# Attention rows spread by DMA through scratch memory in place of selection matmuls

### What does this kernel compute?

```python
Q, K, V = proj(Wq, bq), proj(Wk, bk), proj(Wv, bv)       # 16 heads of 8 features
K_sample = K[:, :, sample_idx, :]                        # 35 sampled positions
QK_s = jnp.einsum('bhld,bhsd->bhls', Q, K_sample) * scale
M = QK_s.max(axis=-1) - QK_s.mean(axis=-1)
_, top_idx = jax.lax.top_k(M, U)                         # 25 of 64 queries
scores = jnp.einsum('bhud,bhld->bhul', Q_red, K) * scale
out_red = jnp.einsum('bhul,bhld->bhud', jax.nn.softmax(scores, axis=-1), V)
out = broadcast(V.mean(axis=2, keepdims=True))           # for the queries not chosen
out = out.at[bi, hi, top_idx].set(out_red)
x = layernorm(x + out @ Wo + bo)
```

### What was edited?

The items that spread queries and keys, and the selection matrices, are gone. SyncE stores the four tensors of parts (`qhi`, `qlo`, `khi`, `klo`) in scratch memory, waits for these stores, and reads them back in twelve DMAs that place them in the rows of `QS` and `KS`. The value means of a chunk are now one matmul with one row for each sequence; these rows go through scratch memory too and are read back over 64 rows each into `att`. The first scores of a body wait for the spread rows of its chunk. The host permutes the columns of the query and key weights, so that the rows of one DMA lie together, and the key projections leave out one column that nobody reads.

```diff
--- before.py
+++ after.py
@@ -68,12 +68,12 @@
 SLOTS = [
     ["A xT", "F mT", "A xS"],
     ["A q", "A k0"],
-    ["A v", "A k1"],
-    ["A sq0", "A sq1", "F sel"],
-    ["A sq2", "A sq3", "A sk00", "A sk01"],
-    ["F aT", "A sk10", "F y", "A sk11"],
-    ["A sk20", "A sk21", "A sk30"],
-    ["A vm", "A sk31", "F x1T"],
+    ["A k1", "A v"],
+    ["F sel", "A vm"],
+    [],
+    ["F aT", "F y"],
+    [],
+    ["F x1T"],
 ]
 
 
@@ -150,16 +150,16 @@
         hot, cnt = sb("hot", [P, NS]), sb("cnt", [P, 1])
         SELW = NS + 2
         selbd = sb("selbd", [P, 2, SELW])
-        rep = sb("rep", [P, 4, 4, P], F16)
         xin = sb("xin", [P, 2, TC, D])
         xb = sb("xb", [P, 2, TC, D])
         xT = sb("xT", [P, BC, KW])
         qhi, qlo = sb("qhi", [P, BC, L], F16), sb("qlo", [P, BC, L], F16)
-        khi, klo = sb("khi", [P, BC, KW], F16), sb("klo", [P, BC, KW], F16)
+        khi, klo = sb("khi", [P, BC, SW], F16), sb("klo", [P, BC, SW], F16)
         QS = sb("QS", [P, 2, 4, BC, L], F16)
         KS = sb("KS", [P, 2, 4, BC, SW], F16)
         VB = sb("VB", [P, 2, BC, H // 2, 2 * (HD + 1)])
         att = sb("att", [P, 2, TC, D])
+        vmean = sb("vmean", [BC, D])
         nmax, smax = sb("nmax", [P, 2, 8]), sb("smax", [P, 2, 8])
         PR = sb("PR", [P, 2, 8, L])
         PT = sb("PT", [P, 2, 4, P])
@@ -195,6 +195,9 @@
         filled = [sem(f"spare{i}_filled") for i in range(2)]
         emptied = [sem(f"spare{i}_emptied") for i in range(2)]
         hi_made = sem("high_parts_made")
+        parts_stored = sem("query_and_key_parts_stored")
+        q_spread, k_spread = sem("query_rows_spread"), sem("key_rows_spread")
+        vm_stored, vm_spread = sem("value_means_stored"), sem("value_means_spread")
         scored = sem("scores_filled")
         scores_read = sem("scores_read")
         shifted = sem("scores_shifted")
@@ -232,14 +235,53 @@
                     src = x[bass.ds(BC * c, BC)].rearrange("(t b) l d -> b l t d", b=2)
                     sp.dma_start(xin[L * b2:L * b2 + L, par], src[b2]).then_inc(x_loaded[par], 16)
 
+            def spread_parts(c):
+
+                m, par = c + 1, (c + 1) % 2
+                wait(sp, q_spread, 128 * (m - 1))
+                wait(sp, k_spread, 64 * (m - 1))
+                sp.wait_ge(hi_made, 3 * m + 1)
+                sp.dma_start(k.q_parts[par, :, 0], qhi[:].rearrange("p b l -> p (b l)")).then_inc(parts_stored, 16)
+                b, n = spare_bank(c, "A q")
+                sp.wait_ge(emptied[b], n)
+                sp.dma_start(k.q_parts[par, :, 1], qlo[:].rearrange("p b l -> p (b l)")).then_inc(parts_stored, 16)
+                sp.wait_ge(hi_made, 3 * m + 3)
+                sp.dma_start(k.k_parts[par, :, 0], khi[:].rearrange("p b l -> p (b l)")).then_inc(parts_stored, 16)
+                for name in ("A k0", "A k1"):
+                    b, n = spare_bank(c, name)
+                    sp.wait_ge(emptied[b], n)
+                sp.dma_start(k.k_parts[par, :, 1], klo[:].rearrange("p b l -> p (b l)")).then_inc(parts_stored, 16)
+                wait(sp, scored, UNITS * c)
+                sp.wait_ge(parts_stored, 64 * m + 64)
+                for j in range(4):
+                    for part in range(2):
+                        rows = slice(32 * j + 16 * part, 32 * j + 16 * part + 16)
+                        src = k.q_parts[par, j, part].rearrange("(a d t) n -> a d (t n)", a=1, t=4)
+                        sp.dma_start(QS[rows, par].rearrange("p t b l -> p (t b l)"),
+                                     src.to_broadcast([2, HD, 4 * BC * L])).then_inc(q_spread, 16)
+                    rows = slice(32 * j, 32 * j + 32)
+                    src = k.k_parts[par, j].rearrange("(a r) (d t) n -> a (r d) (t n)", a=1, t=4)
+                    sp.dma_start(KS[rows, par].rearrange("p t b l -> p (t b l)"),
+                                 src.to_broadcast([2, 2 * HD, 4 * BC * SW])).then_inc(k_spread, 16)
+                b, n = spare_bank(c, "A vm")
+                sp.wait_ge(emptied[b], n)
+                sp.dma_start(k.vm_rows[par], vmean[:]).then_inc(vm_stored, 16)
+                if c >= 1:
+                    b, n = spare_bank(c, "F aT")
+                    sp.wait_ge(filled[b], n)
+                sp.wait_ge(vm_stored, 16 * m + 16)
+                wait(sp, vm_spread, 32 * m)
+                for b2 in range(2):
+                    src = k.vm_rows[par].rearrange("(t b) d -> b t d", b=2)
+                    sp.dma_start(att[L * b2:L * b2 + L, par], src[b2].partition_broadcast(L)).then_inc(vm_spread, 16)
+
             load(0, 0)
             load(1, 1)
-            for pair in range((NCH - 2) // 2):
-
-                sp.wait_ge(xb_made, 2 * pair + 1)
-                load(2 * pair + 2, 0)
-                sp.wait_ge(xb_made, 2 * pair + 2)
-                load(2 * pair + 3, 1)
+            for c in range(-1, NCH - 1):
+                if c + 3 < NCH:
+                    sp.wait_ge(xb_made, c + 2)
+                    load(c + 3, (c + 3) % 2)
+                spread_parts(c)
 
         @block.gpsimd
         def _(pool):
@@ -248,23 +290,15 @@
             pool.wait_ge(consts, 1)
             pool.iota(lrow[L:P], pattern=[[0, 1]], base=0, channel_multiplier=1).then_inc(consts, 1)
             pool.wait_ge(consts, 2)
-            pool.memset(rep[:], 0.0).then_inc(consts, 1)
             pool.memset(selbd[:], 0.0).then_inc(consts, 1)
             pool.memset(VB[:], 0.0).then_inc(consts, 1)
             pool.memset(top0[:], BIG).then_inc(consts, 1)
             pool.memset(rstd[:], 0.0).then_inc(x1_kept, 1)
-            pool.wait_ge(consts, 6)
+            pool.wait_ge(consts, 5)
             for half in range(2):
 
                 pool.memset(VB[L * half:L * half + L, :, :, :, (HD + 1) * half + HD], 1.0).then_inc(consts, 1)
-                pool.wait_ge(consts, 7 + half)
-            for kind, (k0, k1) in enumerate(((0, 1), (2, 3), (0, 2), (1, 3))):
-                for t in range(4):
-                    v = rep[:, kind, t].rearrange("p (j k d) -> p j k d", j=4, k=4)[:, :, k0:k1 + 1:k1 - k0, :]
-                    pool.affine_select(out=v, in_=v, compare_op=ALU.not_equal, fill=1.0, base=-HD * t,
-                                       pattern=[[-32, 4], [0, 2], [-1, HD]], channel_multiplier=1
-                                       ).then_inc(consts, 1)
-
+                pool.wait_ge(consts, 6 + half)
             def body(c, par, scores, prepare, finish):
                 n = 1 - par
                 if finish:
...
@@ -328,8 +362,7 @@
                         last = pe.matmul(bank[:], Wqs[:], xT[:, :, 0:L], start=True, stop=True)
                     elif name in ("A k0", "A k1"):
                         h = int(name[-1])
-                        last = pe.matmul(bank[:, 0:4 * KW], Wk[:],
-                                         xT[:, 4 * h:4 * h + 4, :].rearrange("p b s -> p (b s)"),
+                        last = pe.matmul(bank[:, 0:4 * SW], Wk[:], xT[:, 4 * h:4 * h + 4, 0:SW],
                                          start=True, stop=True)
                     elif name == "A v":
                         wvh = Wv[:].rearrange("p (a b d) -> p a b d", b=2, d=HD)
@@ -338,23 +371,7 @@
                                 last = pe.matmul(bank[L * hh:L * hh + L, L * n:L * n + L], xT[:, n, 0:L],
                                                  wvh[:, :, hh, :], start=True, stop=True)
                     elif name == "A vm":
-                        for n in range(BC):
-                            mean = xT[:, n, KW - 1:KW].to_broadcast([P, L])
-                            last = pe.matmul(bank[L * (n % 2):L * (n % 2) + L, P * (n // 2):P * (n // 2) + P],
-                                             mean, Wv[:], start=True, stop=True)
-                    elif name[:4] == "A sq":
-                        t = int(name[4])
-                        kept("A q")
-                        pe.matmul(bank[:], rep[:, 0, t], qhi[:].rearrange("p b l -> p (b l)"), start=True, stop=False)
-                        last = pe.matmul(bank[:], rep[:, 1, t], qlo[:].rearrange("p b l -> p (b l)"),
-                                         start=False, stop=True)
-                    elif name[:4] == "A sk":
-                        t, h = int(name[4]), int(name[5])
-                        kept("A k1")
-                        pe.matmul(bank[:, 0:4 * SW], rep[:, 2, t], khi[:, 4 * h:4 * h + 4, 0:SW],
-                                  start=True, stop=False)
-                        last = pe.matmul(bank[:, 0:4 * SW], rep[:, 3, t], klo[:, 4 * h:4 * h + 4, 0:SW],
-                                         start=False, stop=True)
+                        last = pe.matmul(bank[0:BC, 0:D], xT[:, :, KW - 1], Wv[:], start=True, stop=True)
                     elif name == "F mT":
                         pe.wait_ge(scores_read, UNITS * c)
                         last = pe.matmul(bank[0:TC * H, 0:P], M[:, prv], ident[:], start=True, stop=True)
@@ -381,12 +398,8 @@
```

(34 more changed lines are left out.)

### What does the profiler show before the change?

How to read it: one execution, slowest core, us unless ns; L and a number is a source line. 1 busy time by engine, 2 the same in 40 slices (tenths; PEclk the granted TensorE clock), 3 DMA queues, 4 the chain that set the end, 5 groups by cost and what they waited for, 6 DMA issues and landing times. The chain is left out here.

```text
span 1463.4 us, 27314 instructions
## 1 busy us (share of the span) xinstructions
PE 1255.9 (86%) x9815; PEld 911.6 (62%) x9842; DVE 1118.1 (76%) x2739; ACT 842.4 (58%) x1619; POOL 509.0 (35%) x458
## 2 busy tenths in 40 slices
PE   5888888888888837888898888888866999999996
PEld 2555666666666625666666666666644777777774
DVE  1688777877778737887888888888856888878885
ACT  3677777767777425545555545555544555555554
POOL 3011111111111124766667666567542222222222
PEclk9999999999999657999999999999987999999998
DMA  1000000000000011000000000000001000000001
GB/s 31 10 9 9 9 17 9 9 9 9 16 10 2 2 41 60 15 15 15 15 15 15 19 21 20 15 15 15 1 0 49 8 15 15 8 15 15 15 8 22
DMA packets 55222, 22.75 MB, mean 16 GB/s; under 512 B 35888, under 2 KB 54064, under 8 KB 55088
## 3 DMA queue, kind: packets, MB, share of 16 engines
q1 hardware_dynamic: 55088, 21.01, 5.9%
HBM read 16.80 MB, written 4.19 MB: 14 GB/s over the span
## 5 line engine op out<-in xcount | busy, mean ns | idle before, releaser
L820 POOL TENSOR_TENSOR hl<-hg,hh 128x512 fp32r<-128x512 f32 x176 | 248.0, 1416 | 188.3 <-ACT hh L935 151.0
L935 ACT CAST hh<-hg 128x512 fp32r<-128x512 f32 x256 | 158.6, 620 | 221.4 <-DVE hg L1010 221.3
L1010 DVE SCALAR_TENSOR_TENSOR hg<-psH,gs 128x512 f32<-128x512 f32 x256 | 171.0, 684 | 58.9 <-PE psH L883 56.5
L1302 ACT ACTIVATE sg<-psgate 128x512 f32<-128x512 f32 x144 | 85.8, 596 | 146.1 <-PE psup L1252 146.1
L1353 DVE TENSOR_TENSOR tu<-sg,psup 128x512 f32<-128x512 f32 x128 | 87.9, 686 | 63.7 <-ACT sg L1302 63.7
L1029 DVE SCALAR_TENSOR_TENSOR wm<-ids,whl 128x512 fp32r<-128x512 int32 x128 | 136.4, 1067 | 0.0
L1228 POOL TENSOR_TENSOR hl<-hg,hh 128x512 fp32r<-128x512 f32 x48 | 62.0, 1293 | 202.7 <-ACT hh L1309 202.7
L272 POOL TENSOR_TENSOR rstd<-vare,minus_half 128x4 f32<-128x4 f32 x16 | 16.3, 1018 | 334.2 <-DVE vare L645 334.2
L881 PE MATMUL psH<-XTh,Wih 128*128 128x512 f32 x256 | 114.4, 447 | 20.1 <-DVE hg L1010 19.3
L406 PE MATMUL psP<-ident,PR 128*128 128x128 f32 x512 | 93.1, 310 | 42.6 <-ACT PR L504 42.6
L420 PEld LDWEIGHTS psO<-VB,PT 128*64 128x64 f32 x2048 | 77.3, 142 | 58.7 <-ACT PT L498 30.1
(11 more groups left out here) (215 smaller groups left out, 3250.4 us busy)
## 6 DMA issues: line engine op xcount, KB each, us to landing
xin<-in_x SPq DMA_DIRECT2D x32, 128.0 KB, 2.8
wts<-in_ctx SPq DMA_DIRECT2D x32, 128.0 KB, 3.0
ids<-in_itok_BxS2xS SPq DMA_DIRECT2D x32, 128.0 KB, 3.1
out<-x3s SPq DMA_DIRECT2D x32, 128.0 KB, 2.4
hg<-in_w_in SPq DMA_DIRECT2D x4, 256.0 KB, 4.2
hg<-in_w_out SPq DMA_DIRECT2D x4, 256.0 KB, 4.2
hg<-in_w_up SPq DMA_DIRECT2D x2, 192.0 KB, 3.0
hg<-in_w_down SPq DMA_DIRECT2D x2, 192.0 KB, 3.3
```

Of the source, the lines that this page charges most:

```text
L820: pool.tensor_tensor(hl[:, u % 4], hg[:, u % 4], hh[:, u % 4].bitcast(F32), ALU.subtract).then_inc(lo_made["gpsimd"], 1)
L935: act.copy(hh[:, u % 4], hg[:, u % 4]).then_inc(hi_made, 1)
L1010: stt(hg[:, u % 4], psH[u % 2][:], 0.0, gs[:, u // 2 % 2], ALU.max, ALU.mult).then_inc(gated, 1)
```

### How long did it take before?

| | |
|---|---|
| median of 3 runs | 1462.24 us (1461.79 to 1462.49) |
| profiled execution, its own time | 1465.24 us |
| its span | 1463.4 us |
| busy over the span: TensorE, VectorE, ScalarE, GpSimd | 86%, 76%, 58%, 35% |
| mean granted TensorE clock | 0.934 |
| mean share of the 16 DMA engines | 0 or 1 tenth in each slice of the page |
| an x load of 128 KB, issue to landing | 2.8 us (median) |
| attention stage | to about 540 us |

### What happened to the run time?

Slower: a run takes 44.3% more time than it did.

The kernel takes 2109.98 us (median of 4 runs, 2101.7 to 2116.23) against 1462.02 us before: 1.443 times as long (95% interval 1.438 to 1.448), 648 us more. The other two layers are untouched; the last scores of the attention stage start at 1164.9 us instead of 511.8.

The account below looks back on a forecast made before the run. TensorE was the nearest bound of a 30.7 us body; with the DMA chain on the path the period becomes 41.6, +132 us over 12 bodies, -21 for ends and start, +7 for clock: 1580 us, range 1520 to 1650.

Parts of the forecast that it names:

- The place of the new work on the path: Attention stage: SyncE loads and spreads only behind GpSimd's x-plus-bias, 3.9 us after the next scores' old start; those scores wait.
- The length of the DMA chain: Between x-plus-bias and first scores: issues 3.7 us, landing 2, twelve spreads up to 7.5, landing 2; 15 at most, 13 taken.
- What a body saves: Attention body: removed spreading frees TensorE 5.5 us for keys, 3.0 for queries; VectorE's 23.8 stay, so 5 to 6 saved.
- the idle stretches: Attention stage: long waits of the engines may lower the granted clock, which was 0.50 at low TensorE load; 7 us added.
- The first and the last bodies, and the start: First two and last two bodies save about 4 us each, the start some 5 without selection matrices: -21 us.

### Why the direction was right and the size wrong

The prediction said slower, 1580 us with at most 1650; measured were 2110. In the changed kernel SyncE issues, for each chunk, an x load, four stores of the query and key parts to scratch memory and twelve spreading DMAs that read them back; together they are called the DMA chain here. X-plus-bias is GpSimd's last addition of a body, after which the x buffer may be loaded again, and the first scores are the matmuls with which a body begins. Step by step:

- **The place of the new work on the path: right.** It said that SyncE starts the spreading of the next chunk only behind GpSimd's x-plus-bias, at the end of each body, and that the first scores then wait for the whole DMA chain. They do: in a body of the kernel after, x-plus-bias ended at 223.95 us and the scores started at 264.26, with every engine idle between. With the spreading moved ahead of that wait, and nothing else changed, the time fell from 2110 to 1763 us.

- **The length of the DMA chain: wrong, and the main error.** It was put at 13 us (15 as an upper estimate): issues of 0.62 us each and two landings of about 2 us. The issues were sized well (0.51 to 0.67 us each). The landings were not: the spread rows took 28.2 us from the first issue to the scores where the forecast had 9.5, and the stores 10.7 where it had about 4.5; with the x load's 1.4 the chain took 40.3 us. The forecast gave the new transfers a landing like that of an x load, for which in single moments up to nine tenths of the DMA engines' time was busy. But each spreading DMA reads its rows through a leading dimension of two copies (its access pattern names the same rows twice, in its outermost dimension), and while these rows landed only 0.13 of the 16 DMA engines' time was busy, two engines, at 52 GB/s for the 1.3 MB of a chunk (64 KB eight times, 200 KB four times: 26 us at that rate). With the rows arranged so that no DMA has that leading dimension, same bytes and packets, 0.63 of the DMA engines were busy, the 28.2 us became 12.3, and 2110 us became 1867. The stores, whose destination has a leading dimension of four, ran at 0.26; no run changed them.

The Trainium skill states this rule: *DMA: Bandwidth & Descriptors*, section "Rules for kernel authors", says that an outermost dimension below 16, such as a leading broadcast of c copies, confines a DMA to at most c engines. By that rule the trace agrees: 0.13 is two of 16 for the two copies, 0.26 four of 16 for the stores. With that rule, the diff alone would have been enough to see this.

- **What a body saves: wrong, nothing was saved.** The forecast took 6 us off a body, from 34.6 to 28.6 between first scores and x-plus-bias, because TensorE was its nearest bound and lost some 10 of 27 us. Measured were 34.8 to 38.5 us, 37.5 on average. With the leading copies taken out of the spreading DMAs and the spreading moved ahead as well, no body of the steady part waits for a DMA any more, and a body took 34.4 us from x load to x load against 30.7 before; with the spreading left out from the third chunk on, 34.4 too. What came instead was a lower clock: the granted clock of a body fell from 0.94 to 0.70 (the two levels are 0.50, 1.2 GHz, and 1.00, 2.4 GHz), so that 362 matmuls kept TensorE busy as long (27.9 us) as 400 had (27.1). In that body the clock fell where TensorE, waiting for other engines, had been busy for 1.74 of 4 us, and stayed at 0.50 into the next body. Giving TensorE 32 useless matmuls a body raised the clock to 1.00 and made the kernel faster, 1502.6 us against 1543.4; with 16 the clock stayed at 0.68 and the kernel was slower, 1568.2. The forecast had named the clock, but only for the idle stretches, at 7 us.

*TensorE: Matmul & The Clock Gate* of the Trainium skill, section "What's actually happening", puts it so: "the default state is throttled, and activity releases the throttle." The trace agrees as far as it goes: 0.50 in the 40 us of the gap, 1.00 in the filled body.

- **The first and the last bodies, and the start: wrong.** The first two bodies and the last two were to save 4 us each, because they have no finishing chain or no load to wait for, and the start 5. The first body took 48.2 us instead of 26.5, and the last two 48.7 and 49.0 instead of 30.7 (first scores to first scores), since 28 us of spreading and 11 to 12 of stores behind the projections are longer than a body even when they start early. The second took 78.5, like those that wait for x-plus-bias. And the first scores came at 59.5 us instead of 33.5.

**The sum.** From x load to x load the period was (1002.72 - 145.50) / 11 = 77.9 us where 41.6 were forecast and 30.7 stood before. By the first scores, the twelve bodies from the second on took 569 us more than before, the first body 22, the last two 36, and the start 26; together the 653 us by which the last chunk's scores come later, against 648 for the whole kernel.

**The main cause**, then: the spreading DMAs run on two of 16 DMA engines and start only behind x-plus-bias. Undoing both of these, and keeping everything else of the change, took the time from 2110 to 1543 us, 567 of the 648. Of the 82 us that are left, 41 came back with the 32 useless matmuls that lifted the clock. The other 41 are not settled: 9 are a later start (first scores at 42.6 instead of 33.5 us), and the filled bodies at 32 us are still above 30.7, which can be the fill itself or the new order of the items. No run put the old order back, so that the low clock is shown to cost time, but not that taking the matmuls away is all that lowered it. What the removed matmuls would be worth at a full clock was not seen, since the clock didn't stay full without them.

### What carries over to other kernels?

Before a DMA is priced, read the outermost dimension of both its access patterns, and price it by a transfer of the same kind: the x load here kept up to nine tenths of the DMA engines busy, the copies ran on two of 16, and the DMA row of the page (1 tenth, while everything waits) is how that looks. Then look where in the issuing engine's program the transfer stands: behind a wait for the end of a body, its whole length is added to each period. And work taken from TensorE isn't a gain in proportion: look at the granted clock of the stretch, since a thinner body may run at the lower one and take longer.

### What did the runs show of the hardware?

- Spreading DMAs whose source led with two copies ran on two DMA engines' worth of time, 0.13 of 16, at 52 GB/s; the stores with a leading four at 0.26 and 79 GB/s; spreading DMAs of 8 or 16 distinct rows at 0.63 and 132 GB/s. So the gain is less than the engines gained: by these figures about 25 GB/s for each busy engine with two of them, and about 13 with ten.
- The copies also cost at the issue: in the chunks shown, two issues of query rows took 1.21 to 1.34 us with them and 0.77 to 0.80 without.
- With some 10 us of TensorE work taken out, the items put in a new order and no wait for a DMA, a body took longer: 34.4 us at a granted clock of 0.70, against 30.7 at 0.94 with the work in place. Useless work made it shorter, 32.0 us at 1.00 with 32 matmuls, or longer, 37.6 us at 0.68 with 16; the clock rose in the one and not in the other.
